# Two convolution layers: projection and combine in one block, with the folds in the ramp and the first chunks of b fetched early

**Trace summary.** How to read it: one execution, slowest core, us unless ns; L and a number is a source line. 1 busy time by engine, 2 the same in 40 slices (tenths; PEclk the granted TensorE clock), 3 DMA queues, 4 the chain that set the end, 5 groups by cost and what they waited for, 6 DMA issues and landing times. The chain is left out here.

```text
span 1887.1 us, 38540 instructions
## 1 busy us (share of the span) xinstructions
PE 1611.4 (85%) x10716; PEld 1058.7 (56%) x10716; DVE 1415.6 (75%) x4747; ACT 1225.7 (65%) x2982; POOL 1011.9 (54%) x1722
## 2 busy tenths in 40 slices
PE   5999968998759979789999959997848999999987
PEld 2444437786655568655555448886734444444442
DVE  5999940356879879789999801557937999999986
ACT  5999954432749979668888825334856666667641
POOL 5888840145767800067777600446845656656642
PEclk9999988999989989889999979997957999999999
DMA  3687755489895372058988654788965666666652
GB/s 117 188 229 201 211 143 151 151 274 303 308 330 168 112 293 115 14 173 237 254 235 247 178 148 129 254 287 272 378 164 146 186 183 183 184 184 187 177 136 85
DMA packets 387914, 373.42 MB, mean 198 GB/s; under 512 B 155040, under 2 KB 303264, under 8 KB 385696
## 3 DMA queue, kind: packets, MB, share of 16 engines
q1 hardware_dynamic: 342688, 304.32, 55.1%
q10 hardware_dynamic: 45056, 67.13, 10.3%
HBM read 186.80 MB, written 150.99 MB: 179 GB/s over the span
## 5 line engine op out<-in xcount | busy, mean ns | idle before, releaser
L1534 DVE TENSOR_TENSOR ex_xe<-ex_spread,ex_xd 128x512 f32<-128x512 f32 x512 | 317.6, 683 | 20.7 <-PE ex_spread L1785 17.5
L474 ACT ACTIVATE cp_sig<-cp_pv 128x384 f32<-128x384 f32 x512 | 243.6, 491 | 69.5 <-PE cp_pv L525 64.9
L1801 PE MATMUL ex_po<-ex_xe,ex_expert 128*64 128x512 f32 x1024 | 249.6, 609 | 0.0
L454 ACT ACTIVATE cp_xn<-cp_x,cp_lift,cp_rstd 128x64 f32<-128x64 f32 x512 | 195.7, 438 | 34.8 <-POOL cp_lift L402 34.8
L525 PE MATMUL cp_pv<-cp_weight,cp_zt 64*128 64x320 f32 x1024 | 188.3, 472 | 15.0 <-DVE cp_b_stage L353 6.8
L1656 ACT ACTIVATE ex_xn<-ex_x,ex_lift,ex_rstd 128x64 f32<-128x64 f32 x512 | 181.9, 429 | 21.1 <-POOL ex_lift L1578 21.1
L525 PE MATMUL cp_pv<-conv_weight,cp_zt 64*128 64x320 f32 x1024 | 175.8, 458 | 19.4 <-DVE cp_b_stage L353 18.5
L814 POOL TENSOR_TENSOR cc_p<-cc_p,cc_room 128x512 f32<-128x512 f32 x64 | 104.5, 1633 | 137.8 <-DVE cc_room L783 137.6
L1624 POOL TENSOR_TENSOR ex_rest<-ex_turned,ex_rest 128x512 f32<-128x512 f32 x64 | 81.8, 1279 | 172.7 <-ACT ex_turned L1716 172.7
L429 POOL TENSOR_TENSOR cp_b_stage<-cp_b_stage,cp_mask 128x256 f32<-128x256 f32 x256 | 152.0, 615 | 35.1 <-DVE cp_b_stage L353 35.1
L351 DVE SCALAR_TENSOR_TENSOR a_res<-cp_pv,cp_mask,cp_sig 128x64 f32<-128x64 f32 x512 | 132.8, 324 | 25.0 <-ACT cp_sig L474 18.8
(11 more groups left out here) (211 smaller groups left out, 3649.8 us busy)
## 6 DMA issues: line engine op xcount, KB each, us to landing
gate_scratch<-cp_sig SPq DMA_DIRECT2D x128, 256.0 KB, 2.7
b_scratch<-cp_b_stage SPq DMA_DIRECT2D x128, 256.0 KB, 3.8
cc_room<-b_scratch SPq DMA_DIRECT2D x128, 256.0 KB, 2.8
ex_xd<-ex_xt SPq DMA_DIRECT2D x256, 128.0 KB, 2.5
cp_x<-in_x SPq DMA_DIRECT2D x64, 256.0 KB, 3.2
cc_room<-gate_scratch ACTq DMA_DIRECT2D x64, 256.0 KB, 4.1
cc_p<-in_x SPq DMA_DIRECT2D x64, 256.0 KB, 4.1
after_conv<-cc_p ACTq DMA_DIRECT2D x64, 256.0 KB, 3.8
```

What stands on the lines that cost most here:

```text
L454: ins = act.activation(xn[u.mod(3)][:, i, 0, :], xs[u.mod(8)][:, 0, i, :], ACT.Identity, scale=rstd[q][:, k, i * H:i * H + 1], bias=lift[q ...
L474: act.activation(sig[u.mod(2)][:, :, :, i, :].rearrange("p k h c -> p h k c"), pv[slot(u, i)][:, :, 0:3 * C].rearrange("p h (k c) -> p h k ...
L1534: dve.tensor_tensor(xe[u.mod(2)][:, :, h, i * P:(i + 1) * P], pb[k][:].rearrange("p (e t) -> p e t", e=EP), xd[u.mod(8)][:, h, i * P:(i + ...
L1801: ins = pe.matmul(po[h * HALF:(h + 1) * HALF, :], expert[:, e, :], xe[u.mod(2)][:, e, h, :], start=e == 0, stop=e == EP - 1)
```

**Starting point.**

| what | value |
|---|---|
| median of three runs | 1893.46 us |
| the profiled execution: its time, its span | 1888.95 us, 1887.1 us |
| busy: PE, DVE, ACT, POOL | 1611.4, 1415.6, 1225.7, 1011.9 us |
| first load of x issued | 8.33 us |
| layer 0: last product on DVE ends, first sum on PE begins | 265.64 us, 288.49 us |
| layer 1: last product on DVE ends, first sum on PE begins | 1085.44 us, 1108.55 us |
| matmuls of the sums (L702), median of one | 379 ns |
| DMA rate in the sums of layer 0, 300 to 330 us | 143 to 159 GB/s |

**Computes.**

```python
def conv(z, mask, ...):                       # layer 0 and layer 1, each with its own weights
    zn = layer_norm(z)                        # after a first normalisation of x
    a = mask * sigmoid(zn @ w_ag + b_ag) * (zn @ w_ap + b_ap)
    b = mask * sigmoid(zn @ w_bg + b_bg) * (zn @ w_bp + b_bp)
    p = einsum('bikc,bjkc->bijc', a, b)       # the sums
    return (layer_norm(p) @ w_z + b_z) * sigmoid(zn @ w_g + b_g)

x = x + conv0(norm(x))
t = x + scan(norm(x))                         # 32 x 1024 tokens: batch norm, then a recurrence
x = t + conv1(norm(t))
x = x + experts(norm(x))
```

**Modification.**

- `conv_project` and `conv_combine` of a layer put their instructions into one block, with no scope's end between them. The constants of the start are made in the first layer's block.
- The fold of the projection's weight (first layer) and of the output weight (both layers) are done in the ramp of `conv_project`, in the unused second half of `b_stage`; PE waits for them once, before the first unit.
- `conv_combine`'s buffers are laid over those of `conv_project`: the sums of the first half (`ptile`) over `b_stage` and others, the six buffers of chunks (`room`) over the x buffers 0 to 5.
- SP loads the first six chunks of b in steps 60 to 65 of the projection. Chunk 6 and later follow behind the last stores of b.
- The 32 sums of the first half go into all eight PSUM banks in turn (before: three). ScalarE copies the first one only when the last stores have landed, since the copies overwrite `b_stage` and `sig`.
- SP issues x first, then the mask and the output pack (before: the mask first). DVE waits for the mask only at its first product, POOL still at its start.

```diff
 def conv_project(...):
-    SP:   dma mask; dma x0..x7
+    for q in range(8):
+        sp.dma_start(xs[q][:], ...).then_inc(x_in[q], 16)
+        if q == 3 and OWN:
+            sp.dma_start(pack, packed).then_inc(pack_in, 16)
+    sp.dma_start(mask_sb[:], mask).then_inc(mask_in, 16)
+    sp.dma_start(pack_out, packed_out).then_inc(pack_out_in, 16)
...
+    FETCH = G - 4
     def step(s):                              # SP
         store_gate(s - 1)
         load(s + 10)
         store_b(s - 1)
         store_sum(s + 8)
+        if FETCH <= s.n < FETCH + 6:
+            fetch_chunk(s.n - FETCH)
+    def fetch_chunk(k):
+        sp.wait_ge(xn_act, G - 7 + k)
+        sp.wait_ge(xn_pool, G - 7 + k)
+        if parts:
+            sp.wait_ge(sum_stored[k], 16 * (G // 8))
+        for q in range(2):
+            sp.wait_ge(b_stored[q], B_STORED * (RB // 2))
+        load_chunk(sp, k)
     run(sp, step)
-    for q in range(2):
-        sp.wait_ge(b_stored[q], B_STORED * (NB // 2))
-        sp.wait_ge(gate_stored[q], 16 * (G // 2))
...
     def step(s):                              # DVE
...
         if s.mod(4) == 2:
             first_guess(s + 6)
+        if OWN and s.n in (-6, -4):
+            fold_own((s.n + 6) // 2)
+        if s.n in (-4, -2):
+            fold_projection((s.n + 4) // 2)
...
     def step(s):                              # PE
+        if s.n == -1:
+            if OWN:
+                pe.wait_ge(own_made, OWN)
+            pe.wait_ge(out_folds, OUT)
         project(s, 0)
         flip(s + 1)
...
+        if OWN and s.n == -5:
+            fold_own()
+        if s.n == -3:
+            fold_projection()
...
+    banks = [pv[q // 2][:, q % 2, :] for q in range(6)] + [tp[:], ty[:]]
 def conv_combine(...):
-    for k in range(CHUNKS + AHEAD + 2):
-        load_b(k)
+    for k in range(6, CHUNKS):
+        load_chunk(sp, k)
+    for stored_there, count in done["b"] + done["sums"]:
+        sp.wait_ge(stored_there, count)
+    for k in range(CHUNKS, CHUNKS + AHEAD + 2):
+        load_chunk(sp, k)
...
     def add_up(k):                            # PE
         pe.wait_ge(b_in[q], (before_it + 1) * 16)
-        if k >= 3:
+        if k == 0:
+            pe.wait_ge(*done["products"])
+        if k >= len(banks) and k < CHUNKS:
+            pe.wait_ge(p_made, k - len(banks) + 1)
+        if k >= CHUNKS:
             pe.wait_ge(p_made, k - 2)
...
+    for stored_there, count in done["b"] + done["gates"] + done["sums"]:   # ACT
+        act.wait_ge(stored_there, count)
     for k in range(CHUNKS):
         take_sums(k)
```

More of the change, by code:

```diff
@@ L9 @@
+import math
 from contextlib import ExitStack
@@ L138, in unit_steps, with conv_project @@
         step(Unit(0, s, False, body))
[L141 to L165, removed]
 MAGIC = 0x5f3759df - (1 << 22) - (1 << 31)
-def conv_project(nc, tag, x, mask, packed, a_res, b_dram, gate_dram, ident, numbers, parts=None, weight=None, before=None):
+def conv_project(nc, m, block, x, mask, packed, packed_out, a_res, b_dram, gate_dram, ident, numbers, weight, weight_out,
+                 bias3, room_at, load_chunk, parts=None, before=None):
     KINDS = 5
@@ new lines, in conv_project @@
+    b_stage = m.sb("b_stage", [P, 2, H, CHUNKS, BLK, CH])
+    sig = [m.sb(f"sig{q}", [P, 3, H, R, C]) for q in range(2)]
+    xn = [m.sb(f"xn{q}", [P, R, H, C]) for q in range(3)]
+    zt = [m.sb(f"zt{q}", [P, R * P]) for q in range(2)]
+    mask_sb = m.sb("mask", [P, H, N])
+    stats = [m.sb(f"stats{q}", [P, 4, T, 3]) for q in range(2)]
+    half_var = [m.sb(f"half_var{q}", [P, 4, T]) for q in range(2)]
+    shifted = m.sb("shifted", [P, 4 * T], I32)
+    guess = m.sb("guess", [P, 4 * T], I32)
@@ new lines, in conv_project @@
+    pack, fold = cut(0, P + 2 + COLS), cut(512, P)
+    pack_out, fold_out, offset = cut(768, 2 * P + 2 + C), cut(1152, P), cut(1280, P)
+    rest = [cut(1408 + C * q, C) for q in range(2)]
+    part = [cut(1536 + C * q, C // 2).bitcast(BF16) for q in range(3)]
+    bank_out = pv[2][:, 1, :]
+    mask_in = m.sem("mask_in")
+    pack_in, pack_out_in, own_made, own_folded, out_folds, out_folded = (
+        m.sem(n) for n in ("pack_in", "pack_out_in", "own_made", "own_folded", "out_folds", "out_folded"))
@@ new lines, in conv_project, with _, load, store_sum @@
+    if before:
+        before(m, block, b_stage[:].rearrange("p q h n i c -> p (q h n i c)"), pv)
+    @block.sync
+    def _(sp):
+        def load(u):
+            if not u.real or u.n < 8:
+                return
+            if (u - 8).real:
+                sp.wait_ge(xn_act, u.n - 7)
+                sp.sem_inc(seen, 1)
+                sp.wait_ge(xn_pool, u.n - 7)
+                sp.sem_inc(seen, 1)
+                if parts:
+                    sp.wait_ge(sum_stored[u.mod(8)], u.div(8) * 16)
+                    sp.sem_inc(seen, 1)
+            source = parts[0] if parts else x
+            sp.dma_start(xs[u.mod(8)][:], source[:, :, row_block(u), :]).then_inc(x_in[u.mod(8)], 16)
+        def store_sum(u):
+            if not parts or not u.real:
+                return
+            sp.wait_ge(summed, u.n + 1)
+            sp.dma_start(x[:, :, row_block(u), :], xs[u.mod(8)][:]).then_inc(sum_stored[u.mod(8)], 16)
+        def store_gate(u):
+            if not u.real:
+                return
+            sp.wait_ge(sig_made, u.n * R + R)
+            sp.dma_start(gate_dram[:, :, row_block(u), :], sig[u.mod(2)][:, 2]).then_inc(gate_stored[u.mod(2)], 16)
+        def store_b(u):
+            if not (u - PER).real or u.mod(PER) >= PIECES:
+                return
+            sp.wait_ge(masked, u.div(PER) * PER)
+            chunks = bass.ds(u.mod(PER) * PIECE, PIECE)
+            blk = u.div(PER, -PER)
+            for k in range(H):
+                sp.dma_start(b_dram[blk // RB, chunks, :, k, blk % RB].rearrange("n p i c -> p n (i c)"),
+                             b_stage[:, blk % 2, k, chunks].rearrange("p n i c -> p n (i c)")
+                             ).then_inc(b_stored[blk % 2], 16)
+        def step(s):
+            store_gate(s - 1)
+            load(s + 10)
+            store_b(s - 1)
+            store_sum(s + 8)
+            if FETCH <= s.n < FETCH + 6:
[8 more added lines that the diff above has]
+            load_chunk(sp, k)
+        run(sp, step)
@@ new lines, in _, with normalise, take, gates @@
+    @block.scalar
+    def _(act):
+        def normalise(u, part):
+            if not u.real:
+                return
+            q, k = (u.base // 4) % 2, u.mod(4)
+            if part == 0:
+                act.wait_ge(refined, u.div(4) * REFINES + REFINES)
+                if (u - 3).real:
+                    act.wait_ge(xt_made, u.n - 2)
+            for i in range(part * R // 2, (part + 1) * R // 2):
+                ins = act.activation(xn[u.mod(3)][:, i, 0, :], xs[u.mod(8)][:, 0, i, :], ACT.Identity,
+                                     scale=rstd[q][:, k, i * H:i * H + 1], bias=lift[q][:, k, i * H:i * H + 1])
+            if part:
+                ins.then_inc(xn_act, 1)
+        def take(u):
+            if not u.real:
+                return
+            act.wait_ge(xt_made, u.n + 1)
+            if (u - 2).real:
+                act.wait_ge(v_made, (u.n - 1) * R * H)
+            act.activation(zt[u.mod(2)][:], tp[:], ACT.Copy).then_inc(zt_made, 1)
+        def gates(u, i):
+            if not u.real:
+                return
+            if i == 0 and (u - 2).real:
+                act.wait_ge(gate_stored[u.mod(2)], u.div(2) * 16)
+                act.wait_ge(prod_made, (u.n - 1) * R)
+            act.wait_ge(v_made, (u.n * R + i + 1) * H)
+            act.activation(sig[u.mod(2)][:, :, :, i, :].rearrange("p k h c -> p h k c"),
+                           pv[slot(u, i)][:, :, 0:3 * C].rearrange("p h (k c) -> p h k c", k=3),
+                           ACT.Sigmoid).then_inc(sig_made, 1)
+        def step(s):
+            gates(s, 0)
+            gates(s, 1)
+            take(s + 1)
+            normalise(s + 3, 0)
+            gates(s, 2)
+            gates(s, 3)
+            normalise(s + 3, 1)
+        run(act, step)
@@ L539, in newton @@
+    banks = [pv[q // 2][:, q % 2, :] for q in range(6)] + [tp[:], ty[:]]
+    done = {"products": (prod_made, N), "b": [(t, B_STORED * (NB // 2)) for t in b_stored],
+            "gates": [(t, 16 * (G // 2)) for t in gate_stored],
+            "sums": [(t, 16 * (G // 8)) for t in sum_stored] if parts else []}
+    return banks, done
 def newton(pool, numbers, guess, half_var, root, rstd, done, base):
@@ L548, in newton, with chunk_loads, buffer, load_chunk @@
     pool.tensor_tensor(rstd, guess, root, ALU.mult).then_inc(done, 1)
-def conv_combine(nc, tag, x, packed, a_res, b_dram, gate_dram, out, ident, ones3, numbers):
+def chunk_loads(m, room, b_dram):
+    CHUNKS = C // CH
+    b_in = [m.sem(f"b_in{q}") for q in range(6)]
+    chunk_used = m.sem("chunk_used")
+    def buffer(k):
+        if k < CHUNKS:
+            return k % 6, k // 6, k - 6
```

(61 more changed lines are left out.)

1550 lines of the change are left out of this document (706 added, 844 removed).

**Forecast.** The prediction took order, not throughput, to bound the kernel: 45 us gained over both layers' pauses and sums, plus 3 us at the start, less 1.5 us in the second ramp, gives 46.5 us, so 1847.0 us, range 1839.0 to 1857.0.

**After the run.** The edit saved 1.7% of the run time.

The change makes the kernel faster by 1.7%, less than forecast. The median of four runs is 1859.13 us (1857.7 to 1862.5), that of the kernel before 1894.03 us: 34.9 us less, where 46.5 were forecast, and 2.1 us above the range that was given. The ratio is 0.9826, 95% interval 0.9806 to 0.9845. Two later medians of the same changed kernel, six runs each, are 1859.28 us (ratio 0.9813, 0.9787 to 0.9838) and 1860.63 us (0.9816, 0.9788 to 0.9844).

What follows compares the result with a forecast made beforehand.

Steps and rivals of the forecast that it cites:

- That the pauses vanish, about 22.7 us each: Between last product and first sum of b: six chunks already in SBUF, so TensorE starts at about 265.8, not 288.49.
- That TensorE waits about 3.3 us for the seventh chunk: In the sums: chunk 6's load, behind eight stores, arrives at 279.5; six chunks last to about 276.2.
- That the clock holds, so that the 3.1 us lost after the old pause are won back: In the first sums: TensorE should keep its clock; before, two slow chunks after the pause lost 3.1 us.
- That the fold gives back 1.5 us in the second ramp: In the second layer's ramp: the fold comes after the scan, costing 1.5 us.
- That 3 us of the 7 of earlier loading stay at the start: At program start: first load of x moves from 8.33 to about 1 us; 3 us of the 7 kept.
- Both named obstacles: At the start: GpSimd waits for a mask loaded behind eight blocks of x; TensorE waits for both folds in the ramp.
- The way to a slower kernel, loads starved behind stores and ramps stalled on the folds: In sums and ramps: starved TensorE and fold stalls cost more than 46 us, ending near 1900 us; slower chance 0.02.
- The 45 us forecast for pauses and sums together: From last product through the sums: last copy at 325.5 instead of 348.0, 22.5 us gained in each layer.

**Why the forecast had the direction right and the size wrong.**

The main cause of the gain is that two pauses without a product or a sum, 23.1 and 23.4 us long from the start of the last product to the first sum, shrank to 0.4 us each. With the first chunks loaded behind the last stores, as the only edit to the changed kernel, the pauses were 13.9 and 14.3 us and the kernel took 1884.69 us; with three PSUM banks instead of eight it took 1868.92. So of the pauses' 45.8 us the removed resets, barriers and fold blocks together give 18.4 (no run takes them apart) and the early loads 27.3 (one 0.1 is rounding). The eight banks keep 8 to 10 us from being lost again, because ScalarE's copies must wait until the last stores have landed.

The forecast was 46.5 us, the measured gain 34.9. The stages of the traces add up to that: 45.8 from the pauses, less 7.6 for the first 32 chunks of both layers together (118.0 us before, 125.6 after, each the mean of its traces), plus 1.5 from the first ramp (22.8 to 21.3), less 4.6 in the second (15.8 to 20.3): 35.1 us. That the sum comes so near is in part luck, since the spans of single traces of one kernel differ by up to 10 us in the stages that it leaves out.

Point by point:

- **That the pauses vanish, about 22.7 us each.** Right: 22.7 and 23.0 in the first trace.
- **That TensorE waits about 3.3 us for the seventh chunk.** Nearly right: 3.42 and 4.27 us in the first trace, 3.71 and 3.52 in the second, 4.09 and 3.64 in the third, 3.8 in the mean, so 1.0 us too little for both layers.
- **That the clock holds, so that the 3.1 us lost after the old pause are won back.** This step failed in its mechanism, and it is the largest single part, 4.3 us of the 11.6 that were missing. The forecast set the wait in the middle of the sums and then let the next 26 chunks run at 1.73 us each. In the first trace the granted clock was at 0.50, 1.2 GHz, as TensorE came back from 3.42 us of idling, and two chunks took 6.43 us instead of 3.56. Over both layers of three traces the loss was 1.4 to 2.9 us a layer, 2.1 in the mean; after the old pause of 23 us it was 2.3 to 3.1. With the idle time filled by eight matmuls of no use, the clock stayed at 2.4 GHz and the two took 3.56 us; over the first 32 chunks that saved 2.2 and 2.0 us of the traces' means. With the loads of the seventh and eighth chunk put between the last stores there was neither that wait nor a fall, and the 32 chunks took 58.4 and 57.9 us instead of 62.7 and 62.9. The forecast also took 3.1 us, the loss of the first layer in one trace, as what both layers would win back; the mean of four is 2.7, which is 0.8 us of the miss.
- **That the fold gives back 1.5 us in the second ramp.** Mis-sized by 3.1 us: 4.6. The forecast gave no working for its 1.5. TensorE's wait for the fold stood ahead of the first transpose in program order, so it held TensorE until VectorE had done its statistics, its first guess and then the fold. With the wait moved behind that transpose, the ramp took 15.7 us, as before the change, with the fold's work still in it.
- **That 3 us of the 7 of earlier loading stay at the start.** Mis-sized by 1.5 us: 1.5 stayed. Both named obstacles were real: with GpSimd's wait for the mask moved the first transpose came at 18.7 us, with the fold's wait moved at 18.4, with both (and the two loads between the stores) at 15.2, against 21.3.
- **The way to a slower kernel, loads starved behind stores and ramps stalled on the folds.** Both were there, but small against the 46 us that they would have had to cost: 3.4 to 4.3 us of waiting a layer in the sums and 4.6 in the second ramp.

The 45 us forecast for pauses and sums together came out as 38.2 (45.8 less 7.6), 6.8 short. Of these the fallen clock has 4.3, the longer wait 1.0, the smaller loss before 0.8, and 0.7 is spread over small terms. With 3.1 from the second ramp and 1.5 from the start that is 11.4 of the 11.6.

That SP issues the stores too slowly was another theory for the wait, and it fell: with four of the eight stores issued by ScalarE the wait was 3.74 and 3.64 us. The eight stores, 2 MB in rows of 256 bytes, need about 12.5 us from the first issue until the last has landed, with 250 to 260 GB/s moved in the middle of it, loads included.

What each single edit is worth is shown in the stages and hardly in the times. With the idle time filled the kernel took 1859.26 us, with the two loads moved 1856.63, with the fold's wait moved 1854.83, with the mask's 1855.61, each with executions that overlap those of the changed kernel (1859.28). The three last together took 1841.71 us against 1860.63, and the stages say the same, 18.7 us.

What stays open is why single executions of one kernel differ by 10 us and more (two traces of the kernel before span 1887.1 and 1897.1). The difference lies for the most part in stages with many loads and stores at once, which were not taken apart. It doesn't explain the miss: the changed kernel's three medians, 1859.13, 1859.28 and 1860.63 us, lie within 1.5 us of each other and all above the upper end of the range, 1857.

**What to carry to other kernels.**

- A wait that is left in the middle of a run of matmuls can cost more than its length: here up to 2.9 us in the clock on top of 3.4 to 4.3 us of waiting. Put a price on both when a transfer is the last to arrive, and look first at whether the load can be issued ahead of stores that nobody waits for yet.
- A semaphore wait placed in an in-order engine's stream holds everything behind it. When work moves into a ramp, put the wait before the first instruction that needs its result, not at the ramp's start: here that was worth 7.5 us in the stages, with the work unchanged.
- When two stages are joined, count the pause, then count separately what the first part of the joined stage now has to wait for.

**What the runs showed of the hardware that was not expected.**

- The clock's fall after a short wait is not the same in each execution. The changed kernel's three traces and those of its versions with the stores on two queues, the fold's wait moved and the mask's wait moved have twelve waits of 3.4 to 4.5 us at this place. After ten of them two chunks of matmuls took 1.4 to 2.9 us more than at the full clock; after two, of 3.64 and 3.86 us, they took 3.56 us with the granted clock at 1.00 through and after the wait. Another wait of 3.64 us was followed by 2.6 us of loss, so the length of the wait alone doesn't decide it. The Trainium skill, TensorE: Matmul & The Clock Gate, What's actually happening, says that the number of slow matmuls of one kernel varies from run to run. The traces agree: the same two chunks of one unchanged kernel lost 1.4 us in one case and 2.9 in another.
- Stores issued from two engines in place of one landed no earlier: 12.6 and 12.5 us from first issue to ScalarE's release, against 12.1 to 12.8 in the changed kernel's three traces.
